# Seven in place of fourteen identity transposes ahead of the first normalised tile, in an adaptive-norm transformer block on eight cores

## The chip, the cores and the metric

The kernel runs on the 8 cores of one Trainium2 chip. Each core takes 256 of the 2 x 1024 tokens and works alone; nothing is exchanged between cores. The time is device microseconds of the slowest core.

## The reference

What is computed is one block: layer norm modulated by a row c, attention with a sliding window of 128 keys and rotary positions, a gated residual, a second modulated norm, a gated feed-forward network and a second gated residual. Cut to what matters (inputs are float32):

```python
mod = (_silu(c) @ wmod).reshape(B, 6, 1, -1)          # sa, ca, ga, sb, cb, gb: 512 values each
h = _layernorm(x) * (1 + ca) + sa
x = x + ga * attention(h, wq, wk, wv, wo)             # 32 query heads, 8 key heads of 128, window 128
h = _layernorm(x) * (1 + cb) + sb
x4 = silu(h @ w1.T + b1) * (h @ w2.T + b2)
x = x + gb * (x4 @ w3.T + b3)
```

ga and gb are kept at least 0.25 away from zero.

## The kernel before

Each core holds three tiles of 128 tokens: one of the tokens before its own (for the window) and its own two. Most products are made with three matmuls of rounded parts (helper `mm3`, lines 323 to 327: high by high, high by low, low by high). The order of work on each engine is written out by hand, one program per engine, with semaphores between them.

What stands at the start of each program matters here.

- **SP** issues the transfers in this order: three tiles of x (line 1232), then for each of the four blocks k of the hidden dimension two blocks of modulation weights (line 1236) and a quarter of the first key weights (line 1237), then further weights.
- **TensorE** (lines 435 to 470): it waits for the identity matrix (`consts`), transposes it eight times into `pY1`, which nobody reads; then it waits for the row c and spreads it over 128 partitions with one matmul (line 442); then it transposes the identity again, `WARM_UP[1]` times (line 444), also unread. Next are the transposes of the three normalised tiles (line 452, four each), which wait for `ln_norm` (tiles 0 and 1, from ScalarE) and `ln_norm_last` (tile 2, from VectorE). Then come the first key projections (line 461): for each k eight matmuls of 128x384 (in the trace each of the four heads shows as two), which wait for h of that k (`ln_act`) and for its weights.
- **ScalarE**: silu of the spread row (line 684), normalised tiles 0 and 1 (line 691), then for each k h = scale x transposed tile + offset (line 697), which waits for the transposes of the third tile (`ln_tr`) and for the modulation columns of k (`mod_one`).
- **VectorE**: statistics of the three tiles (lines 888 to 901), the reduction of each block of modulation weights with silu(c) (line 883) as it lands, in between the third normalised tile (line 921), and after each pair one added to the scale column (line 948), which signals `mod_one`.

After this the units of attention follow, 16 of them, in which TensorE makes scores, transposes, products and projections, and at the end the feed-forward network.

The lines that the change touches stand in TensorE's program:

```python
WARM_UP = (8, 14)
            for _ in range(WARM_UP[0]):
                nc.tensor.transpose(pY1[:, 0:P], ident[:], ident[:])
            pe.wait_ge(b_ones, 1)
            pe.wait_ge(c_in_s, 16)
            nc.tensor.matmul(pY0[:], ones32[0:1, :], csil[0:1, :], start=True, stop=True, skip_group_check=True).then_inc(c_bc, 1)
            for _ in range(WARM_UP[1]):
                nc.tensor.transpose(pY1[:, 0:P], ident[:], ident[:])
```

Of the kernel before, what the change touches and what calls it, by code (L numbers as in the profile page):

```python
# [92 lines left out]

NORM_FIRST = [7]

WARM_UP = (8, 14)


LATE = 7
# [47 lines left out]
def build(nc, c_in, xs_in, mods_in, wts_in, b12_in, b3_in, tabs_in, hneg_in, out):  # L147
    with ExitStack() as ctx:
# [173 lines left out]
        def _(pe):  # L322
# [113 lines left out]

            for _ in range(WARM_UP[0]):
                nc.tensor.transpose(pY1[:, 0:P], ident[:], ident[:])
# [3 lines left out]
# [3 lines that stand above are left out]
# [886 lines left out]
```

## Time and profile before

| what | value |
|---|---|
| median of 2 runs | 233.62 us (232.84 to 234.39) |
| the profiled execution's own time | 233.05 us |
| its span (core 3, the slowest; all: 229.9 to 231.2) | 231.2 us |
| TensorE busy (share of the span) | 223.9 us (97%) |
| VectorE, ScalarE, GpSimd busy | 73%, 66%, 35% |
| mean granted clock of TensorE, by core | 0.867 to 0.871 |

The span runs from a core's first to its last instruction; the time is a little longer. PE is TensorE's matmuls, PEld its weight loads, DVE VectorE, ACT ScalarE, POOL GpSimd; SPq is SyncE's queue. L444 is line 444 of the kernel.

### The profile page before, as it was taken

The numbers are of one execution on the slowest core, as the hardware profiler recorded it, in microseconds if no ns is written. First come the engines' busy times: TensorE is split into PE (matmuls) and PEld (weight loads), VectorE is DVE, ScalarE is ACT, GpSimd is POOL, SyncE is SP. The second block draws the span as 40 slices with busy tenths as digits, with TensorE's granted clock in tenths as the row PEclk, the third lists the DMA queues.
The fourth block names the chain that finished last, engine by engine and source line by source line (L and its number), as shares of the span: only waits on it lengthen the run. The fifth ranks groups of instructions, "written<-read, shape, count | busy, mean of one in ns | idle before, by whom it ended". The sixth has DMA issues, their size and how long they took to land.

```text
span 231.2 us, 4367 instructions; the slowest of 8 cores (229.9 to 231.2 us)
## 1 busy us (share of the span) xinstructions
PE 223.9 (97%) x1200; PEld 195.6 (85%) x1200; DVE 169.9 (73%) x304; ACT 151.9 (66%) x351; POOL 80.7 (35%) x83
## 2 busy tenths in 40 slices
PE   6989999999999999999999999999999999999994
PEld 3845899989989898989899898989998988777784
DVE  2678968776873787776868796758698896965844
ACT  4747865686984768667596779675864979552310
POOL 5300762254241434505041443433532333430610
PEclk9998888888888888888888888888889999999999
DMA  5999593325265442672607535360448780000002
GB/s 162 241 355 302 167 300 133 91 94 178 94 185 185 124 148 94 181 272 81 196 19 257 157 115 186 105 233 25 125 151 190 196 274 24 0 3 1 0 0 91
DMA packets 11832, 33.17 MB, mean 143 GB/s; under 512 B 1441, under 2 KB 1697, under 8 KB 11810
## 3 DMA queue, kind: packets, MB, share of 16 engines
q1 hardware_dynamic: 8928, 27.53, 37.2%
q10 hardware_dynamic: 2882, 5.38, 8.8%
q8 instruction: 10, 0.16, 0.3%
q14 instruction: 12, 0.10, 0.2%
HBM read 32.38 MB, written 0.52 MB: 142 GB/s over the span
## 4 chain that ended last, share of the span: by engine, by line
PE 91%; DMA 4%; DVE 1%; SPq 1%; issue 1%; ACT 0%; DVEq 0%; ACTq 0%
PE pP L325 11%; PE pP L326 11%; PE pP L327 11%; PE pS L390 9%; PE pY L325 8%; PE pY L327 8%; PE pY L326 8%; PE pAv L325 5%; PE pAv L327 4%; PE pAv L326 4%; DMA mod_first_oT<-wmod_blocks 4%; PE pTr L414 4%; PE pP L461 2%; PE pY L461 2%; SPq L1232 1%
## 5 line engine op out<-in xcount | busy, mean ns | idle before, releaser
L828 DVE TENSOR_TENSOR wr<-stage,wr 128x1024 fp32r<-128x1024 f32 x44 | 56.6, 1289 | 3.7 <-ACT wr L618 3.2
L1153 POOL TENSOR_SCALAR_AFFINE_SELECT pm<-pT 128x512 fp32r<-128x512 f32 x32 | 31.9, 998 | 74.7 <-ACT pT L649 52.4
L618 ACT CAST wr<-stage 128x1024 fp32r<-128x1024 f32 x44 | 46.1, 1055 | 0.1
L325 PE MATMUL pP<-hT,wr 128*128 128x256 f32 (+1 forms) x120 | 38.6, 322 | 0.0
L326 PE MATMUL pP<-hT,wr 128*128 128x256 f32 (+1 forms) x120 | 37.4, 312 | 0.0
L327 PE MATMUL pP<-hT,wr 128*128 128x256 f32 (+1 forms) x120 | 37.4, 312 | 0.0
L325 PE MATMUL pY<-wr,oT 128*128 128x512 f32 x64 | 27.2, 426 | 0.4 <-issue 0.2
L1166 POOL TENSOR_TENSOR rB<-rB,tabQ 128x512 f32<-128x512 f32 x16 | 20.5, 1283 | 17.6 <-ACT rB L629 17.4
L327 PE MATMUL pY<-wr,oT 128*128 128x512 f32 x64 | 26.6, 416 | 0.0
L326 PE MATMUL pY<-wr,oT 128*128 128x512 f32 x64 | 26.6, 416 | 0.0
L326 PEld LDWEIGHTS pP<-hT,wr 128*128 128x128 f32 x120 | 26.4, 220 | 0.0
L325 PEld LDWEIGHTS pP<-hT,wr 128*128 128x128 f32 x120 | 26.3, 219 | 0.0
L327 PEld LDWEIGHTS pP<-hT,wr 128*128 128x128 f32 x120 | 26.3, 219 | 0.0
L657 ACT ACTIVATE pr<-pS,mx 128x128 f32<-128x128 f32 x64 | 22.7, 370 | 2.3 <-DVE mx L866 2.0
L390 PE MATMUL pS<-kT,qT 128*128 128x160 f32 x128 | 23.2, 332 | 0.0
L390 PEld LDWEIGHTS pS<-kT,qT 128*128 128x128 f32 x128 | 21.7, 216 | 1.6 <-issue 0.6
L628 ACT COPY rB<-pP 64x512 f32<-64x512 f32 (+1 forms) x19 | 10.4, 549 | 16.8 <-PE pP L327 16.6
L1166 POOL TENSOR_TENSOR rB<-rB,tabK 128x384 f32<-128x384 f32 x8 | 9.4, 1174 | 27.6 <-ACT rB L629 27.6
L642 ACT CAST oT<-pAv 128x512 fp32r<-128x512 f32 x16 | 9.4, 587 | 13.2 <-PE pAv L327 13.1
L325 PEld LDWEIGHTS pY<-wr,oT 128*128 128x128 f32 x64 | 13.2, 206 | 3.2 <-issue 1.1
L327 PEld LDWEIGHTS pY<-wr,oT 128*128 128x128 f32 x64 | 13.2, 205 | 2.8
L326 PEld LDWEIGHTS pY<-wr,oT 128*128 128x128 f32 x64 | 13.2, 207 | 2.1
(214 smaller groups left out, 501.3 us busy)
## 6 DMA issues: line engine op xcount, KB each, us to landing
stage<-weight_pieces SPq DMA_DIRECT2D x44, 512.0 KB, 4.5
mod_late<-wmod_blocks ACTq DMA_DIRECT2D x16, 256.0 KB, 4.2
stage<-weight_pieces SPq DMA_DIRECT2D x4, 256.0 KB, 9.1
mod_first_oT<-wmod_blocks SPq DMA_DIRECT2D x4, 256.0 KB, 9.2
xs<-x_tiles SPq DMA_DIRECT2D x3, 256.0 KB, 3.6
mod_first_early<-wmod_blocks SPq DMA_DIRECT2D x2, 256.0 KB, 5.9
mod_first_pr<-wmod_blocks SPq DMA_DIRECT2D x2, 256.0 KB, 9.4
b_row<-b ACTq DMA_DIRECT2D x1, 512.0 KB, 8.9
```

Of the source, the lines that this page charges most:

```text
L325: nc.tensor.matmul(o, hi_l, hi_r, start=start, stop=False, skip_group_check=True)
L326: nc.tensor.matmul(o, hi_l, lo_r, start=False, stop=False, skip_group_check=True)
L327: return nc.tensor.matmul(o, lo_l, hi_r, start=False, stop=stop, skip_group_check=True)
L390: last = nc.tensor.matmul(pS[:, 256 * w + 32 * w:256 * w + 32 * w + 160], q, kT[:, g, t * P + 32 * w:t * P + 32 * w + 160], start=True, st ...
L414: last = nc.tensor.transpose(pTr[:].rearrange("p (h w q) -> p w h q", h=G, w=4)[:, i], pr[:, u % 2, i, :], ident[:].rearrange("p (h q) -> ...
L618: nc.scalar.copy(wr[:, n % RING, 0, :], stage[:, n % STAGES, :]).then_inc(w_hi, 1)
L628: nc.scalar.copy(rope_b(r, slice(0, 64))[:, 0:cols], o[64:128, 0:cols])
L642: nc.scalar.copy(flat(oT[:, u % 2, 0]), pAv[:]).then_inc(u_ohi, 1)
L657: last = nc.scalar.activation(pr[:, u % 2, i, :], pS[:, 256 * i + P * (i // 2):256 * i + P * (i // 2) + P], ACT.Exp, bias=mx[:, u % 2, i:i ...
L828: nc.vector.tensor_tensor(wr[:, n % RING, 1, :], stage[:, n % STAGES, :], wr[:, n % RING, 0, :], ALU.subtract).then_inc(w_lo, 1)
L1153: last = nc.gpsimd.affine_select(out=pm[:, part], in_=pT[:, part], compare_op=op, fill=0.0, base=0, pattern=[[0, G], [sign, P]], channel_m ...
L1166: nc.gpsimd.tensor_tensor(x, x, rope_table(name, 1), ALU.mult).then_inc(rope_sin, 1)
```

## The change

The second number of `WARM_UP` goes from 14 to 7, so line 444 issues seven transposes of the identity where it issued fourteen. Nothing else is changed.

```diff
-WARM_UP = (8, 14)
+WARM_UP = (8, 7)
```

TensorE's order at the start of its program, between the spreading of c (line 442, from `csil`) and the transposes of the normalised tiles (line 452, from `xhat`), before (-) and now (+):

```order
 L438 MATMUL pY<-ident 128x128 x8
 L442 MATMUL pY<-csil,ones 128x512
-L444 MATMUL pY<-ident 128x128 x14
+L444 MATMUL pY<-ident 128x128 x7
 L452 MATMUL pS<-ident,xhat 128x128 x2
 L452 MATMUL pTr<-ident,xhat 128x128
```

Seven of the fourteen rows between the two are gone; nothing is moved past anything else.

A little later in the same program, the transposes of the third tile and the first projections of k=0, with what they wait for, now (before, these rows are the same):

```order
L452 MATMUL pS<-ident,xhat 128x128 [waits ln_norm_last]
L452 MATMUL pS<-ident,xhat 128x128
L452 MATMUL pTr<-ident,xhat 128x128
L452 MATMUL pAv<-ident,xhat 128x128
L461 MATMUL pP<-h_50,stage 128x384 [waits ln_act,wk0_loaded0]
```

Nothing has moved here; the place is where what follows the removed rows waits for other engines. The orders of VectorE, ScalarE, GpSimd and SyncE are the same in both kernels.

## Rows read from the trace of the kernel before

**Rows 1.** All cores: span and mean granted clock of two.
```profile
core 3: 231.2 us, clock 0.871
core 4: 229.9 us, clock 0.867
```
**Rows 2.** Page, chain that ended last: share of the span by engine.
```profile
PE 91%; DMA 4%; DVE 1%; SPq 1%; issue 1%; ACT 0%; DVEq 0%; ACTq 0%
```
**Rows 3.** Waits of PE on core 3 from 20 us on: us, times, longest.
```profile
PE pY L325 <- issue: 0.2, 1, 0.2
```
**Rows 4.** Chain in order of time, core 3: start us, us, what.
```profile
3.85 9.05 DMA mod_first_oT<-wmod_blocks
...
18.60 1.57 PE pP L461 x4
```
**Rows 5.** Timeline of PE, core 3: start us, us, instruction, count [idle before].
```profile
5.96 3.25 PE L444 MATMUL pY<-ident 128*128 128x128 f32 x14
9.00 0.63 PE L452 MATMUL pS<-ident,xhat 128*128 128x128 f32 x2
...
10.26 0.27 PE L452 MATMUL pTr<-ident,xhat 128*128 128x128 f32 x1
10.37 0.27 PE L452 MATMUL pAv<-ident,xhat 128*128 128x128 f32 x1
10.48 0.38 PE L452 MATMUL pS<-ident,xhat 128*128 128x128 f32 x2
...
11.82 1.53 PE L461 MATMUL pP<-h,stage 128*128 128x384 f32 x4 [0.75 <-ACT h L697]
...
15.45 1.57 PE L461 MATMUL pP<-h,stage 128*128 128x384 f32 x4 [0.81 <-ACT h L697]
```
**Rows 6.** Timeline of ACT and DVE, core 3, same columns.
```profile
6.75 0.81 ACT L691 ACTIVATE xhat<-xs,mv 128x512 f32<-128x512 f32 x1
7.80 0.81 ACT L691 ACTIVATE xhat<-xs,mv 128x512 f32<-128x512 f32 x1 [0.24 <-DVE mv L901]
...
9.34 0.55 DVE L921 TENSOR_SCALAR xhat<-xs,mv 128x512 f32<-128x512 f32 x1 [0.51 <-POOL mv L1186]
...
10.41 0.15 DVE L948 TENSOR_SCALAR modc<-modc 128x1 f32<-128x1 f32 x1
...
10.90 0.67 ACT L697 ACTIVATE h<-pS,modc 128x384 f32<-128x384 f32 x1 [0.77 <-PE pS L452]
...
14.28 0.15 DVE L948 TENSOR_SCALAR modc<-modc 128x1 f32<-128x1 f32 x1
...
14.53 0.67 ACT L697 ACTIVATE h<-pS,modc 128x384 f32<-128x384 f32 x1 [2.35 <-DVE modc L948]
```
**Rows 7.** Stretches, core 0 (first row) and core 3: length; PE, PEld, DVE, ACT, POOL; granted clock; DMA.
```profile
16.00:18.00 2.00, 2.00 (x6) 1.11 (x6) 2.00 (x7) 1.40 (x4) 0.00 (x0) 0.82 1.05 356
...
0.00:16.00 16.00, 12.37 (x46) 8.84 (x47) 8.35 (x28) 9.07 (x15) 4.77 (x16) 1.00 0.86 251
16.00:18.00 2.00, 2.00 (x7) 1.08 (x6) 2.00 (x7) 1.21 (x4) 0.00 (x0) 0.87 0.95 300
18.00:170.00 152.00, 151.63 (x846) 137.59 (x845) 114.49 (x189) 109.64 (x258) 56.86 (x49) 0.81 0.48 155
```
**Rows 8.** Timelines of PE: core 2 (9.83, 10.07), core 0 (5.95, 11.39), core 4 (last two).
```profile
9.83 0.40 PE L452 MATMUL pS<-ident,xhat 128*128 128x128 f32 x2
10.07 0.27 PE L452 MATMUL pTr<-ident,xhat 128*128 128x128 f32 x1
...
5.95 3.25 PE L444 MATMUL pY<-ident 128*128 128x128 f32 x14
...
11.39 0.38 PE L452 MATMUL pAv<-ident,xhat 128*128 128x128 f32 x1
...
13.41 1.45 PE L461 MATMUL pY<-h,stage 128*128 128x384 f32 x4
14.70 1.45 PE L461 MATMUL pP<-h,stage 128*128 128x384 f32 x4
```

## The prediction

> **What bounds the kernel now.** I read the view of all cores first: the slowest core (3) takes 231.2 us, core 4 takes 229.9, so there are 1.3 us between them [rows 1]. The chain that ended last is 91% TensorE [rows 2]: the end moves with TensorE's work unless that engine idles somewhere. After 20 us it waits for 0.2 us in all on core 3 [rows 3], so what is lost before 20 us arrives at the end one for one, and nothing later swallows it.
>
> The first 16 us are different, and the change lies in them. The chain of core 3 goes there through a transfer of 9.05 us, from 3.85 to 12.90 [rows 4]: a block of the modulation weights for k=1. VectorE reduces it and is done at 14.28 + 0.15 = 14.43, ScalarE makes h for k=1 from 14.53, and TensorE's second group of first projections (line 461) starts at 15.45 after a wait of 0.81 us [rows 5, 6]. TensorE's own early work is not what core 3 waited for.
>
> The reader is to see two speeds of the same transposes of 128x128. The fourteen of line 444 take from 5.96 to 9.00, 0.217 us each; at line 452 two starts are 0.11 apart from 10.26 on [rows 5]. That is a factor of two, TensorE's two levels of 1.2 and 2.4 GHz, so on core 3 the clock rises at about 10.2. The column of granted clock reads 1.00 over 0 to 16 [rows 7] and does not show this step; it shows a later one, 0.87 over 16 to 18 and 0.81 from there to 170. The rise does not come at one time on all cores: core 2 has it by 9.83 (two transposes in the 0.24 to 10.07), while on core 0 the transpose at 11.39 still takes 0.38, against 0.27 at the upper level, so it comes at about 11.6 [rows 8]. There the engine had worked almost without a pause since line 444 began, at 5.95.
>
> **The change, part by part.** It takes away seven transposes of line 444: 7 x 0.217 = 1.52 us of TensorE [rows 5]. Nobody reads them; no other instruction, transfer or wait is added or moved.
>
> *What comes sooner.* TensorE is free at 9.00 - 1.52 = 7.48. The first normalised tile is ready at 6.75 + 0.81 = 7.56, the second at 7.80 + 0.81 = 8.61, the third (VectorE) at 9.34 + 0.55 = 9.89 [rows 6]. From a result to the matmul that waits for it I take 0.25, as from h (14.53 + 0.67 = 15.20) to 15.45. So the tiles' transposes start at 7.81, 8.86 and 10.14, where the last began at 10.48. h of k=0 also needs the modulation column, ready at 10.41 + 0.15 = 10.56; such a wait ended 0.1 later for k=1 (14.43 to 14.53), so h starts at 10.65 in place of 10.90, and the first projection at 11.57 in place of 11.82 [rows 5, 6]. These 0.25 us are hidden: k=0 is eight matmuls of 0.3225 us at the upper level (core 4: four from 13.41 to 14.70) [rows 8], 2.58 us, and would end at 14.15, and k=1 cannot start before 15.45. Without that cover (blocks that land early) the gain would be 0.25 here.
>
> *What goes away with the work.* Where the engine was busy from 5.96 to the third tile, it now has pauses: 0.33 before the first tile, 0.18 before the second (8.68 to 8.86), 0.41 before the third (9.73 to 10.14) and some 0.5 before the first projection (11.0 to 11.57). Unbroken work begins only at 11.57. No row shows line 461 at the lower level; doubling its 0.3225, as the transposes double, gives 0.645, and eight take 5.16 us, until 16.73. If the clock rises at a time e after 11.57, k=0 ends at 14.15 + (e - 11.57)/2. Up to e = 14.17 this is no later than 15.45 and costs core 3 nothing; from then on each us costs half a us.
>
> When does it rise? Bounds from the nearest rows: core 2 rose 3.9 us after line 444 began, core 0 about 5.6 us after [rows 8]. The same delays from 11.57 give e = 15.5 and 17.2. At 15.5, k=0 ends at 16.12, 0.67 late. At 17.2, k=0 is late by 1.28 (16.73), and the 0.47 us of k=1 at the lower level lose 1 - 0.393/0.645 = 0.39 of themselves, 0.18 more: 1.46 (0.393 is line 461 at a granted clock of 0.81, four in 1.57) [rows 4]. In the middle, e = 16.3, it is 1.07. The bound from below is a rise no later than now, at no cost.
>
> *The granted clock of 0.81.* It starts near 16.6 on core 3 (0.87 over 16 to 18) and near 16.1 on core 0 (0.82) [rows 7], although core 0's clock rose 1.4 us after core 3's: it does not follow a core's own rise. If it stays there, core 3 loses the 1.15 us that k=1 had at full speed before it, 3.6 matmuls x 0.07 = 0.25, and the sum is 1.07 + 0.25 = 1.3. If it moved by as much as the rise (6 us, to 22.6), some nineteen matmuls would run at 0.3225 in place of 0.393 and the loss would be made good: 0. I take 0.9, nearer the first, since the two cores speak for a start that does not move with a rise. The Trainium skill, "TensorE: Matmul & The Clock Gate", Part 1 under "Seeing it yourself", says that a die goes to 13/16 of the clock some 5 to 20 us after a third core begins dense matmuls; the trace agrees on the level (0.81), and by that rule the stretch would move with the late start and the sum would be nearer 0.
>
> *Other cores.* A core without a wait before k=1, as core 4 (starts at 13.41 and 14.70) [rows 8], began k=0 at about 13.41 - 1.37 = 12.04 and loses (e - 12.04)/2 from there, 2.1 us at e = 16.3; with 229.9 it would reach 232.0, under core 3's 231.2 + 1.07. The slowest core stays of core 3's kind.
>
> **Sum.** The profiled execution took 233.05, its slowest core 231.2. 233.05 + 0.9 = 233.95. The median of the two runs, 233.62, lies 0.57 above the profiled one, so the forecast is **234.5 us**, which is no change that can be told: a measurement of this kernel tells about 2% (4.7 us), and this is 0.4%.
>
> **The rivals.**
> - *The clock rises about when it did* (by 14.2). For it: transposes at the lower level still fill most of 6 to 11 us. Against it: the pauses, 0.9 us up to the third tile. Time: 233.6. Chance 0.28.
> - *The transposes do not lift the clock at all,* and the rise comes at a time of its own. For it: the rise times spread from 9.8 to 11.6 over the same program. Against it: on core 3 it came at 10.2, between two transposes, with nothing but transposes since 5.96 [rows 5]. Time: 233.6 too. Chance 0.07. The Trainium skill's page "TensorE: Matmul & The Clock Gate", "Part 4: PE-mode transpose", has this rule, that transposes do not count as busy in the same way; the rows of core 3 speak against it.
> - *A gain: the earlier start counts.* h of k=0 waited 0.77 us for the third tile's transposes [rows 6], of which 0.25 can be had before the modulation column ends it. Against it: core 3, which ends last, then waits for a transfer. It decides only if on the slowest core the blocks land early and the clock rises no later. Time: 233.62 - 0.25 = 233.4, less on cores with the column earlier. Chance 0.09.
> - *The other side: slower by over 2%.* The lower level lasts far into the projections. Past 16.73 each us at it costs 0.39; 4.7 us are reached if it lasts to 16.73 + (4.7 - 1.28)/0.39 = 25.5. Against it: from 11.57 the engine has unbroken work, and neither core 0 nor core 2 needed more than 5.6 us of that. Time: from 238.3. Chance 0.04.
>
> **How the numbers follow.** The forecast, a rise after 14.2 and within the first two groups, has 0.52; its own range is 233.6 (all made good) to 235.3 (233.62 + 1.46 + 0.25). The two runs, 232.84 and 234.39, scatter by 0.8 to each side. Downwards the range takes in the rivals at 233.4 and 233.6 with most of that scatter: 232.9. Upwards 235.3 and most of it: 236.0. Outside lie the last rival and the ends of the scatter, under 2 in 10. No case reaches 4.7 us of gain: faster 0.01; slower 0.04; same 0.95.
>
> **What would show it.** Right: line 452 starts near 7.8, with pauses before each tile, and the third tile is still 0.2 us apart; line 461's first matmuls come about 0.64 us apart on most cores, with the step to half of that between 14 and 17; the wait before k=1 on core 3 is gone; TensorE waits next to nothing after 20 us; the 0.81 stretch begins between 16 and 23. Wrong: 0.32 apart in k=0 on all cores, or 0.64 beyond k=1, or a late transfer of another block that hides the whole of it.

## The result, and the profile after

The changed kernel takes 221.39 us (median of 11 runs, 218.45 to 240.23) against 232.94 for the kernel before in the same session (10 runs, 232.46 to 239.51): the ratio is 0.9443, with a 95% interval of 0.9393 to 0.9492. It is 5.6% faster where 0.4% slower was forecast; the range (232.9 to 236.0) and the 0.95 for "same" both miss. The ratio compares undisturbed runs only, while the medians take in all: of the twelve executions of the changed kernel (the profiled one of 219.99 us among them) nine took 218.45 to 221.90, and three, in which one to three pairs of cores had a mean granted clock of 0.82 to 0.88, took 231.85, 232.49 and 240.23.

All cores of the profile after, the rows that answer to [rows 1]:

```profile
core 0: 217.2 us, clock 1.000
...
core 3: 217.4 us, clock 1.000
core 4: 215.7 us, clock 0.999
```

The mean granted clock was 0.871 on core 3 and is 1.000. In this execution the stretch of 0.81 is not shorter or later, it is absent. By stretch, core 3 (columns as in [rows 7]), to be held against the rows there:

```profile
0.00:16.00 16.00, 12.65 (x35) 7.76 (x36) 9.96 (x34) 10.12 (x17) 4.77 (x16) 1.00 0.85 247
16.00:18.00 2.00, 2.00 (x7) 1.14 (x6) 2.00 (x8) 1.15 (x3) 0.00 (x0) 1.00 1.04 393
18.00:170.00 152.00, 148.11 (x934) 132.67 (x933) 122.87 (x204) 119.47 (x285) 65.45 (x55) 1.00 0.55 172
```

And the same core of the kernel before, at the place where the stretch of 0.81 ends:

```profile
170.00:175.00 5.00, 5.00 (x34) 4.78 (x33) 3.86 (x7) 4.84 (x14) 2.88 (x3) 0.81 0.53 137
175.00:177.00 2.00, 2.00 (x12) 1.72 (x11) 1.96 (x3) 0.21 (x1) 0.47 (x1) 0.98 0.96 279
```

Before, core 3 was at 0.81 from near 16.6 to near 175.2 us, 159 us in all. Now it does 934 matmuls in the 152 us from 18 to 170 where it did 846. By an estimate from these counts the 846 would now take about 152 x 846/934 = 137.7 us, a gain of 14.3. From 170 to 175.2 the clock gives at most another 5.2 x 0.19 = 1.0. The start takes 1.26 back (below). That is 13.0 to 14.0, and the span fell by 231.2 - 217.4 = 13.8.

If all the work had followed the clock, 159 us at 0.81 would have become 159 x 0.81 = 129, a gain of 30. Half of that did not arrive, and two views show where it went. Waits of PE on core 3 from 20 us on (us in total, times, longest; the four largest), against one of 0.2 us in [rows 3]:

```profile
PE pTr L414 <- ACT pr L669: 1.2, 2, 0.7
PE pY L325 <- DVE oT L875: 1.2, 1, 1.2
PE pY L325 <- DVE wr L828: 0.5, 2, 0.4
PE pS L390 <- ACT pr L657: 0.5, 2, 0.2
```

The chain that ended last by engine (compare [rows 2]), from the page of after, which is of core 0:

```profile
PE 65%; DVE 8%; DMA 7%; issue 6%; ACT 6%; POOL 6%; ACTq 1%; DVEq 0%; POOLq 0%
```

TensorE's share of the chain falls from 91% to 65%, on core 3 too: at full clock it is no longer the only bound there. The waits in sight are only about 4 us; the larger part lies in the matmuls, which did not come 19% closer together. Matmuls of 128x256 in an unbroken run on core 3, nineteen starts apart before and twenty-one starts apart after:

```profile
60.00 0.30 PE L326 MATMUL pP<-hT,wr 128*128 128x256 f32 x1
...
62.53 0.30 PE L327 MATMUL pP<-hT,wr 128*128 128x256 f32 x1
```

```profile
57.03 0.28 PE L327 MATMUL pP<-hT,wr 128*128 128x256 f32 x1
...
59.55 0.28 PE L327 MATMUL pP<-hT,wr 128*128 128x256 f32 x1
```

From start to start that is 2.53/19 = 0.133 us at 0.81 and 2.52/21 = 0.120 at full clock, 10% less; for 128x512 it is 0.262 (63.52 to 67.45, fifteen starts apart) and 0.227 (60.76 to 64.17), 13% less. What holds these matmuls at full clock was not tried.

The start itself went nearly as forecast. PE of core 3 in order of time, after, to be held against [rows 5] (start us, us, instruction, count, idle before):

```profile
5.95 1.75 PE L444 MATMUL pY<-ident 128*128 128x128 f32 x7
7.70 0.66 PE L452 MATMUL pS<-ident,xhat 128*128 128x128 f32 x2
...
9.34 0.66 PE L452 MATMUL pS<-ident,xhat 128*128 128x128 f32 x2 [0.55 <-ACT xhat L691]
...
10.69 0.66 PE L452 MATMUL pS<-ident,xhat 128*128 128x128 f32 x2 [0.26 <-DVE xhat L921]
...
12.23 2.90 PE L461 MATMUL pP<-h,stage 128*128 128x384 f32 x4 [0.46 <-ACT h L697]
14.93 1.95 PE L461 MATMUL pY<-h,stage 128*128 128x384 f32 x4
16.71 1.45 PE L461 MATMUL pP<-h,stage 128*128 128x384 f32 x4
```

There are pauses before the second and third tile and before line 461. The first four projections take 14.93 - 12.23 = 2.70 us, 0.675 each, which is the lower level; the next four take 1.78, so the clock rises among them, near 16. k=1 starts at 16.71 without a wait, 1.26 later than the 15.45 of [rows 5]. Its h, though, was made much earlier here than the 14.53 of [rows 6] (ScalarE of core 3):

```profile
12.60 0.67 ACT L697 ACTIVATE h<-pS,modc 128x384 f32<-128x384 f32 x1
```

The transfer that core 3 had waited for landed early in this execution. At the upper level k=0 takes 2.58 us; here it takes 16.71 - 12.23 = 4.48, so the lower level cost 1.90, and nothing hid any of it.

### The profile page after: what moved, and what is told of

Read it like the earlier page. It is cut to its first block, busy times and chain, and to the rows that moved or that the text cites. A ratio compares the mean times of both kernels' runs of the same rounds, so it can differ in the third digit from the quotient of the medians.

```text
span 217.2 us, 4353 instructions; the slowest of 8 cores (214.0 to 217.4 us)
## 1 busy us (share of the span) xinstructions
PE 207.2 (95%) x1193; PEld 176.7 (81%) x1193; DVE 168.1 (77%) x304; ACT 152.0 (70%) x351; POOL 85.8 (39%) x83
## 4 chain that ended last, share of the span: by engine, by line
PE 65%; DVE 8%; DMA 7%; issue 6%; ACT 6%; POOL 6%; ACTq 1%; DVEq 0%; POOLq 0%
PE pP L325 7%; PE pP L327 7%; PE pP L326 7%; PE pY L325 6%; PE pY L327 6%; PE pY L326 6%; DMA mod_late<-wmod_blocks 5%; PE pS L390 5%; PE pAv L325 3%; PE pAv L327 3%; PE pAv L326 3%; PE pP L461 3%; PE pY L461 3%; POOL rB L1166 3%; PE pTr L414 3%
## 5 line engine op out<-in xcount | busy, mean ns | idle before, releaser
L1153 POOL TENSOR_SCALAR_AFFINE_SELECT pm<-pT 128x512 fp32r<-128x512 f32 x32 | 34.9, 1092 | 66.9 <-ACT pT L649 40.2
L828 DVE TENSOR_TENSOR wr<-stage,wr 128x1024 fp32r<-128x1024 f32 x44 | 55.8, 1270 | 2.2 <-ACT wr L618 2.0
L325 PE MATMUL pP<-hT,wr 128*128 128x256 f32 (+1 forms) x120 | 35.8, 298 | 0.4 <-DVE qT L845 0.4
L327 PE MATMUL pP<-hT,wr 128*128 128x256 f32 (+1 forms) x120 | 34.8, 290 | 0.0
L326 PE MATMUL pP<-hT,wr 128*128 128x256 f32 (+1 forms) x120 | 34.8, 290 | 0.0
L325 PE MATMUL pY<-wr,oT 128*128 128x512 f32 x64 | 25.5, 398 | 0.4 <-DVE wr L828 0.4
L326 PE MATMUL pY<-wr,oT 128*128 128x512 f32 x64 | 25.1, 392 | 0.0
L327 PE MATMUL pY<-wr,oT 128*128 128x512 f32 x64 | 25.0, 391 | 0.0
L325 PEld LDWEIGHTS pP<-hT,wr 128*128 128x128 f32 x120 | 22.9, 191 | 0.6 <-issue 0.6
L326 PEld LDWEIGHTS pP<-hT,wr 128*128 128x128 f32 x120 | 22.9, 191 | 0.0
L327 PEld LDWEIGHTS pP<-hT,wr 128*128 128x128 f32 x120 | 22.9, 191 | 0.0
L390 PE MATMUL pS<-kT,qT 128*128 128x160 f32 x128 | 20.3, 301 | 0.9 <-ACT pr L657 0.9
L390 PEld LDWEIGHTS pS<-kT,qT 128*128 128x128 f32 x128 | 18.7, 189 | 3.0 <-issue 2.1
L845 DVE TENSOR_TENSOR qT<-pP,rB 128x512 f32<-128x512 f32 x13 | 9.0, 692 | 9.0 <-POOL rB L1166 8.3
L669 ACT ACTIVATE pr<-pr,rs 128x128 f32<-128x128 f32 x44 | 14.2, 403 | 0.4 <-DVE rs L871 0.3
L325 PEld LDWEIGHTS pY<-wr,oT 128*128 128x128 f32 x64 | 12.1, 188 | 2.7 <-issue 0.6
```

What stands on the lines that cost most here:

```text
L325: nc.tensor.matmul(o, hi_l, hi_r, start=start, stop=False, skip_group_check=True)
L326: nc.tensor.matmul(o, hi_l, lo_r, start=False, stop=False, skip_group_check=True)
L327: return nc.tensor.matmul(o, lo_l, hi_r, start=False, stop=stop, skip_group_check=True)
L390: last = nc.tensor.matmul(pS[:, 256 * w + 32 * w:256 * w + 32 * w + 160], q, kT[:, g, t * P + 32 * w:t * P + 32 * w + 160], start=True, st ...
L669: last = nc.scalar.activation(pr[:, u % 2, i, :], pr[:, u % 2, i, :], ACT.Copy, scale=rs[:, u % 2, i:i + 1])
L828: nc.vector.tensor_tensor(wr[:, n % RING, 1, :], stage[:, n % STAGES, :], wr[:, n % RING, 0, :], ALU.subtract).then_inc(w_lo, 1)
```

## The experiments

The diffs are against the changed kernel. The kernel before ran beside each, and it showed that the chip is found in one of two conditions:

- **Long hold:** the kernel before takes some 233 us; nearly all cores go to 0.81, in its profile at 16 to 17 us, and stay there for some 160.
- **Short hold:** the kernel before takes 223.6 to 225.8 us in the median; all cores go to 0.81 too, but in the profiles of the kernels beside it for some 10 to 35 us the first time and 3 to 22 us when it comes again. A few executions took 235 to 241 us all the same, with mean clocks of 0.83 to 0.89 on cores 0 to 3.

The result above was measured in the long hold. The first experiments (e1 to e4) met the short one and the next (a1) the long one, on the same chip, 268 s apart, so the condition does not belong to a chip. What sets it was not found. In the long hold cores go to 0.81 by pairs (0 and 1, 2 and 3, and so on), and "pairs" below counts, over all executions, how many of the four pairs did.

**e1 to e4, in the short hold.** Four kernels were meant to tell apart the number of identity transposes at line 444, all the transposes before line 461, the pauses, and the level at which line 461 starts.

e1_spread adds the seven again, but in the later pauses:

```diff
+                for _ in range((0, 1, 2)[t]):       # ahead of the transposes of tile t
+                    nc.tensor.transpose(pY1[:, 0:P], ident[:], ident[:])
...
+            for _ in range(4):                      # ahead of line 461
+                nc.tensor.transpose(pY1[:, 0:P], ident[:], ident[:])
```

> Fourteen transposes again, but only seven in line 444; the other seven stand in TensorE's pauses: one ahead of the second tile, two ahead of the third, four ahead of the first projections. Level theory (the stretch at a granted clock of 0.81 comes when both cores of a pair begin the first projections at TensorE's upper level): the engine has few pauses, the clock rises before line 461 on most cores, 0.81 from 16 to 17 us on, 232 to 234 us. Jump theory (it comes when the engine goes from a pause straight to projections at the upper level): the pause ahead of line 461 is mostly filled, so a mean granted clock of 1.0 and 219 to 222 us. Amount theory (it comes with more early transposes): as before, 233 us.

e2_14_fill is the kernel before with six more ahead of line 461:

```diff
-WARM_UP = (8, 7)
+WARM_UP = (8, 14)
...
+            for _ in range(6):                      # ahead of line 461
+                nc.tensor.transpose(pY1[:, 0:P], ident[:], ident[:])
```

> The fourteen transposes of line 444 as before, and six more between the third tile's transposes and the first projections, where TensorE idled for 0.5 to 0.9 us. Level theory: the clock is up as before, so 0.81 as before and 232 to 234 us. Jump theory: no pause ahead of the first projections, so no 0.81, 218 to 221 us. Amount theory: 233 us.

e3_0_14 takes away the first eight in place of the seven, e4_8_0 takes away all fourteen:

```diff
-WARM_UP = (8, 7)
+WARM_UP = (0, 14)    # e3_0_14
+WARM_UP = (8, 0)     # e4_8_0
```

> The eight transposes ahead of the row of c are left out and the fourteen behind it stay: 14 in all, one less than with 8 and 7. Level and jump theories: line 444 runs as before, the clock rises at 9.7 to 11.7, ahead of the first projections, 0.81 from 16 to 17 us on, 232 to 234 us. Amount theory: as with 8 and 7, no 0.81 in most runs, 219 to 222 us.

> The eight ahead of the row of c stay, none behind it. All three theories: no core has the upper level when the first projections begin, so no 0.81 in nearly all runs (with 8 and 7, some runs had it on one pair of cores); the first projections run at the lower level to 15 to 18 us as with seven, 219 to 222 us, and fewer disturbed runs than with seven. A theory that the seven had a use for the clock would say 1 to 2 us more than with seven.

Measured: 225.99 (ratio to before 0.9989, 0.9936 to 1.0041), 225.19 (224.8 to 226.53), 227.46 (226.58 to 228.59) and 226.75 (1.0061, 1.0009 to 1.0113), with the kernel before at 225.76. In all of them every core goes to 0.81 between 17 and 22 us and is back within 36 us of that. Stretches of core 0 of e4_8_0:

```profile
18.00:20.00 2.00, 2.00 (x7) 0.89 1.02 352
20.00:40.00 20.00, 20.00 (x106) 0.81 0.73 223
40.00:60.00 20.00, 19.11 (x125) 0.93 0.33 108
60.00:90.00 30.00, 28.40 (x178) 1.00 0.47 158
```

(PE alone here: length, busy and count, granted clock, DMA.) These four tell nothing about the gain, since the long stretch that the change took away was not there to be taken.

**a1_after, in the long hold.** The changed kernel unchanged, against the kernel before: does the gain belong to the kernel or to the chip?

> The changed kernel itself beside the kernel before, on the chip that the first four experiments ran on or another; the result of each chip tells the two theories apart. Chip theory (how long and how often the granted clock stays at 0.81 is a matter of the chip, and the seven transposes decide only whether it starts at 16 us on a chip that then keeps it): where the kernel before has short stretches of 0.81 and 225 to 226 us, the changed kernel has them too, starting 1 to 4 us later, and takes 224 to 227 us. Kernel theory (the later rise of the clock prevents the stretch on any chip): mean granted clocks of 1.0 and 218 to 222 us, whatever the kernel before takes.

Measured: 221.43, 233.85, 233.86, 233.91, 233.66 and 233.5, with 10 of 24 pairs at 0.81; the kernel before 233.07, with 43 of 44 pairs. Both are needed: the condition gives a long stretch to take away, and the kernel takes it away for some pairs, in some executions for all. One pair at 0.81 is enough to make the slowest core as slow as before. The gain of the result is therefore a matter of chance: in its own series 5 of 48 pairs went to 0.81 and 9 of 12 executions had none, here only 1 of 6 had none, and the median of this series by itself (233.75) shows no gain. In the executions with a pair at 0.81 the changed kernel is 0.4 to 0.8 us above the 233.07 of the kernel before.

**b1_8_0 and b2_spread, in the long hold.** These are e4_8_0 and e1_spread again, now where they can decide. b1 makes line 461 start at the lower level as the changed kernel does; b2 has seven at line 444, as the changed kernel, but fills the pauses, so that line 461 starts at the upper level.

> Eight transposes ahead of the row of c, none behind it, again, in case the kernel before takes 233 us here (its pairs of cores at 0.81 from 16 to 175 us). Level theory (a pair goes to 0.81 when its cores begin the first projections at TensorE's upper level, and stays there): no core has risen by then, so hardly a pair goes to 0.81 in any run, 218 to 222 us in all of them, where seven transposes left 10 to 40% of the pairs at 0.81. Chance theory (any pair goes there or not by chance, whatever the start): some pair at 0.81 and 232 to 234 us in half of the runs or more.

> Seven transposes in line 444 and seven more in the pauses ahead of the second and the third tile and of the first projections, again, in case the kernel before takes 233 us here. Level theory: the clock is up when the first projections begin, so nearly all pairs at 0.81 and 232 to 234 us as before, although line 444 has only seven. Chance theory, or one in which line 444's own count matters: as the changed kernel, some runs at 219 to 222 us.

b2 takes 233.21 us, ratio to before 1.0003 (0.9989 to 1.0016), with 37 of 40 pairs at 0.81. PE of core 0 of b2_spread in order of time (its line 465 is line 461 here):

```profile
11.33 1.06 PE L459 MATMUL pY<-ident 128*128 128x128 f32 x4
12.18 1.50 PE L465 MATMUL pP<-h,stage 128*128 128x384 f32 x4
13.53 1.45 PE L465 MATMUL pY<-h,stage 128*128 128x384 f32 x4
```

The projections run at some 0.33 us each from the first on, and the clock falls to 0.81 between 16 and 18 us (0.90 over that stretch on core 0), as before. So seven in place of fourteen at line 444 are not the cause by themselves. Ahead of line 461 there are as many transposes here as before, so b2 does not tell their number from the level at which line 461 begins; e5 below does. It does show that the pause ahead of line 461 is not needed: the kernel before has one of 0.75 us on core 3 [rows 5], b2 has none on this core, and both are held.

b1 takes 233.83 us, 1.0027 (1.0012 to 1.0042), with 25 of 40 pairs at 0.81 and at least one in every execution. PE of its core 0, then its stretches:

```profile
11.75 2.90 PE L461 MATMUL pP<-h,stage 128*128 128x384 f32 x4 [0.46 <-ACT h L697]
14.44 1.57 PE L461 MATMUL pY<-h,stage 128*128 128x384 f32 x4
```

```profile
20.00:22.00 2.00, 2.00 (x8) 1.17 (x7) 1.50 (x3) 2.00 (x5) 0.00 (x0) 1.00 0.82 288
22.00:24.00 2.00, 2.00 (x8) 1.24 (x7) 2.00 (x4) 1.94 (x4) 0.33 (x1) 0.89 0.65 253
26.00:170.00 144.00, 143.94 (x826) 133.32 (x825) 108.65 (x175) 103.92 (x248) 54.87 (x49) 0.81 0.47 152
```

Its first four projections are at the lower level, and so they are on all eight cores of this profile; the stretch comes all the same, only later (near 23 us), so the level theory of the expectation misses. A start at the lower level makes the stretch rarer, it does not prevent it. The end moves with the start, from near 175.6 us on core 0 before to near 182.9.

**e5_light and e7_pause, in the long hold.** e5 has the fourteen transposes, so that the clock rises as early as before, but lightens the first group of projections: six more identity transposes, unread, ahead of each of its four heads.

```diff
-WARM_UP = (8, 7)
+WARM_UP = (8, 14)
...
                 for h in range(4):
+                    for _ in range(6 if k == 0 else 0):
+                        nc.tensor.transpose(pS[:, TOK:512], ident[:], ident[:])
```

> Fourteen transposes as before; within the first projections of k=0, six identity transposes ahead of each of the four heads, so that this group starts at the upper level but at about half the density (0.65 us of matmuls, 0.65 us of transposes in turn), and ends at about 17. Level theory (the clock must be low when the work begins): 0.81 on nearly all pairs, 233 to 235 us. Step theory (what matters is the size of the step from little work to dense work, by whatever means it is halved): most pairs stay at 1.0, 219 to 223 us.

Measured: 222.13 us (221.33 to 224.8), 0.9517 of before (0.9484 to 0.955), with 0 of 16 pairs at 0.81. PE of core 0 of e5_light in order of time (line 463 is line 461 here), and a stretch:

```profile
12.20 0.85 PE L461 MATMUL pS<-ident 128*128 128x128 f32 x6 [0.49 <-ACT h L699]
12.88 0.81 PE L463 MATMUL pP<-h,stage 128*128 128x384 f32 x2
13.53 0.82 PE L461 MATMUL pS<-ident 128*128 128x128 f32 x6
...
17.44 1.45 PE L463 MATMUL pP<-h,stage 128*128 128x384 f32 x4
```

```profile
18.00:170.00 152.00, 148.59 (x936) 133.06 (x935) 124.50 (x210) 120.42 (x285) 65.77 (x55) 1.00 0.57 175
```

The clock is at the upper level from before 12.20 on (six transposes in 0.68, 0.11 each), TensorE does not pause from there, and yet no pair goes to 0.81 at any time. On cores 3 and 7 of this profile the clock fell back to the lower level from 12.5 to 16 us; the pairs 0 and 1, 4 and 5 were at the upper level all through line 461 and were not held either. So the lower level is not needed. Nor does the number of transposes bring the stretch: e5 has the most of all. Both e5 and the changed kernel come to the full rate of projections in two steps; if the length of the second counts, a longer one should bring the stretch back, which c2 and d2 try.

e7 asks if any pause will set the stretch off later: (8, 0), and ahead of unit 5 TensorE waits while GpSimd writes a tile of constants ten times over.

```diff
-WARM_UP = (8, 7)
+WARM_UP = (8, 0)
...
+                if u == PAUSE:                      # TensorE, ahead of unit 5
+                    pe.sem_inc(pause_ask, 1)
+                    pe.wait_ge(pause_over, 10)
```

> Eight and no transposes, and ahead of the sixth unit of attention TensorE is made to wait about 2 to 4 us for ten small fills on GpSimd, so that it goes from a pause to dense work at the upper level on all cores within 1 to 2 us of each other. Step theory, with the kernel before at 233 us here: pairs go to 0.81 some 4 us after the pause and stay there, 231 to 236 us. If only the start of the program can set it off: granted clock 1.0 throughout and 2 to 4 us more than with eight and none, 221 to 225 us.

Measured: 235.6 us (234.44 to 236.28), 1.0121 (1.009 to 1.0153), with 10 of 20 pairs at 0.81. All cores of its profile:

```profile
core 0: 233.6 us, clock 0.872
...
core 4: 218.4 us, clock 1.000
core 5: 219.7 us, clock 0.992
```

Cores 0 to 3 go to 0.81 near 24 us, at the start. Cores 4 to 7, which got past the start, pause for some 3 us near 85 us and go on at the upper level afterwards; cores 5 and 6 fall to the lower level there for a moment (0.73 and 0.66 over 85 to 90 us), and no stretch of 0.81 follows, where the step theory had one some 4 us after the pause. Resuming the units after this pause does not do what the first projections do.

**c1 to c3, in the short hold.** c1 has e5's fillers in k=1 in place of k=0. c2 is the changed kernel with k=0 done twice, so that k=0 alone lasts as long as two groups (the second pass starts its sums anew, so the product is the reference's). c3 is e5 with three fillers.

```diff
+                    for _ in range(6 if k == 1 else 0):   # c1, with WARM_UP = (8, 14)
+                    for _ in range(3 if k == 0 else 0):   # c3, with WARM_UP = (8, 14)
+                        nc.tensor.transpose(pS[:, TOK:512], ident[:], ident[:])
...
-                for h in range(4):                        # c2
+                for h in [*range(4), *range(4)] if k == 0 else range(4):
```

> Fourteen transposes as before; the identity transposes (six ahead of each head) now stand in the second group of first projections (k=1), so that the group k=0 starts from a pause at the upper level at full density as before, and the dense run of line 461 is broken after about 2.6 us for about 5 us at half density. Step theory (the step from a pause to dense work at the upper level sets it off): nearly all pairs at 0.81 from 16 to 17 us on, 235 to 237 us. Duration theory (what counts is how long the two cores of a pair work densely at the upper level within line 461): few pairs or none at 0.81, 220 to 224 us.

> The changed kernel with the group k=0 of the first projections done twice (the second time over the first), so that it begins at the lower level as in the changed kernel, but after the rise of the clock some 10 us of dense work of line 461 are left, as in the kernel before, in place of 7 to 9. Step and level theories: as the changed kernel, 10 to 40% of the pairs at 0.81, some runs at 221 to 225 us. Duration theory: nearly all pairs at 0.81, from 20 to 23 us on, 234 to 237 us in every run.

> Fourteen transposes as before, and three (in place of six) identity transposes ahead of each of the four heads of k=0, at a third of the time in that group. It ends near 16, and 7.7 us of dense work follow, about as long as in the changed kernel at the upper level. Duration theory: as the changed kernel, 10 to 40% of the pairs at 0.81, undisturbed runs at 219 to 222 us. Step theory: a smaller step than before but at the upper level, so most pairs at 0.81, 233 to 235 us.

Measured, with the kernel before at 223.57: 226.36 (225.2 to 240.77), 227.86 (226.98 to 229.72) and 225.16 (224.77 to 225.61). All go to 0.81, c1 between 23.6 and 26.1 us, c2 and c3 near 20. This tells nothing about the long stretch, so c1 and c2 were run again; c3 was not.

**d1_light_k1, d2_k0_twice and d3_light_k0, in the long hold.** c1, c2 and e5 again.

> The kernel with fourteen transposes and the group k=1 at half density again, in case the kernel before takes 233 us here. Step theory: nearly all pairs at 0.81 from 16 to 17 us on and to 175 us, 235 to 237 us. Duration theory (a pair goes to 0.81 after some 4 to 7 us of unbroken dense work of line 461 at the upper level, and hardly after that stage): only the 5 us of k=2 and k=3 are left unbroken, so few pairs at 0.81, if any from 24 us on, and most runs at 220 to 224 us.

> The changed kernel with the group k=0 done twice again, in case the kernel before takes 233 us here. Step theory: as the changed kernel, 10 to 40% of the pairs at 0.81. Duration theory: the dense work at the upper level is as long as in the kernel before, so nearly all pairs at 0.81, from 20 to 23 us on, 235 to 238 us in every run.

> Fourteen transposes and the group k=0 at half density again, to see whether it holds: where the kernel before takes 233 us, no pair at 0.81 in nearly all runs and 221 to 224 us (both theories); where the kernel before has short stretches of 0.81 and takes 223 to 226 us, it has them too, later by 4 us, and takes 0 to 3 us more than the kernel before.

The kernel before takes 233.12 us, with 24 of 28 pairs at 0.81. d3 takes 222.36 (220.85 to 223.79), 0.9532 (0.945 to 0.9614), 0 of 16 pairs: with e5, 0 of 32. d2 takes 229.69 (222.6, 236.75, 235.97, 223.41), 5 of 16 pairs, none of them in its profile. PE of its core 2:

```profile
11.97 2.90 PE L461 MATMUL pP<-h,stage 128*128 128x384 f32 x4 [0.46 <-ACT h L697]
14.66 2.05 PE L461 MATMUL pY<-h,stage 128*128 128x384 f32 x4
...
25.58 1.45 PE L461 MATMUL pY<-h,stage 128*128 128x384 f32 x4
```

That core does projections without a pause from 11.97 to 26.6, the last 10 us of them at the upper level, and keeps its clock at 1.000. Core 0 of the same profile goes from a pause to full projections at the upper level, as the cores of the kernel before do, and stays in them for 13 us:

```profile
11.50 1.53 PE L461 MATMUL pP<-h,stage 128*128 128x384 f32 x4 [0.91 <-ACT h L697]
```

It is not held either (0.998), and its partner, core 1, began line 461 at the lower level; with cores 3 and 2 it is the same. So neither the length of the unbroken run, on which the duration theory goes, nor a start at the upper level on one core sets the stretch off by itself. It may depend on what both cores of a pair do; that was not tried.

d1 takes 235.33 (220.6 to 235.41), 7 of 16 pairs, where the step theory had nearly all and the duration theory few. All cores of its profile:

```profile
core 1: 217.7 us, clock 1.000
core 2: 233.3 us, clock 0.871
...
core 5: 232.8 us, clock 0.871
core 6: 215.8 us, clock 1.000
```

Two pairs (2 and 3, 4 and 5) are held and two are not, in one execution of one program, and one of each sits on either die. With k=1 lightened and k=0 full, nearly half of the pairs are held, at 17 to 18 us (0.95 over 16 to 18 on core 2, 0.81 from 18 on); with k=0 lightened, none.

**f1 to f3, in the short hold.** The changed kernel, e5 with four fillers, and the changed kernel with four fillers in k=1.

```diff
+                    for _ in range(4 if k == 0 else 0):   # f2, with WARM_UP = (8, 14)
+                    for _ in range(4 if k == 1 else 0):   # f3, WARM_UP as changed
+                        nc.tensor.transpose(pS[:, TOK:512], ident[:], ident[:])
```

> The changed kernel once more, beside two candidates for a better one. Where the kernel before takes 233 us: 10 to 40% of the pairs at 0.81 (step theory: it begins the first projections at the lower level, which lowers the chance but does not end it), so runs at 219 to 222 us and runs at 232 to 234. Where the kernel before has short stretches of 0.81 and takes 223 to 226 us, the changed kernel has them too and takes 0 to 3 us more.

> Fourteen transposes, four in place of six identity transposes ahead of each head of k=0. Where the kernel before takes 233 us: hardly a pair at 0.81 and 220 to 223 us, a little less than with six (0.9 us fewer transposes); if four are too few, some runs at 234 us.

> The changed kernel with four identity transposes ahead of each head of the group k=1, into whose time the rise of the clock falls. Where the kernel before takes 233 us: step theory has fewer pairs at 0.81 than the changed kernel beside it, 0 to 20%, and undisturbed runs 1 to 2 us above those of the changed kernel, 221 to 223 us; if the density after the rise plays no part, 10 to 40% of the pairs as in the changed kernel.

Measured, with the kernel before at 225.29 (224.59 to 225.44): 226.96 (225.87 to 235.51), 227.52 (226.16 to 228.93) and 227.97 (226.69 to 239.32). All go to 0.81, the changed kernel from 19.5 to 22.2 us. Stretches of its core 0:

```profile
18.00:20.00 2.00, 2.00 (x8) 1.21 (x7) 1.67 (x7) 1.61 (x4) 0.00 (x0) 1.00 1.02 333
20.00:22.00 2.00, 2.00 (x6) 1.07 (x6) 1.64 (x3) 1.13 (x2) 0.00 (x0) 0.88 0.91 265
24.00:60.00 36.00, 34.86 (x213) 31.45 (x211) 26.47 (x37) 25.18 (x53) 16.49 (x13) 0.90 0.45 151
```

Where no long stretch is there to be lost, the changed kernel is slower, by 226.96 - 225.29 = 1.67 us in the median, and neither filler makes it faster. That this is the cost of the start alone is not shown, since short stretches of 0.81 come and go in both kernels.

**The runs in the long hold together:**

| kernel | start of line 461 | pairs at 0.81 | median us |
|---|---|---|---|
| before (beside a1, b1 to e7, d1 to d3) | full, upper level | 140 of 148 | 233.07 to 233.12 |
| b2_spread | full, upper level | 37 of 40 | 233.21 |
| b1_8_0 | full, lower level | 25 of 40 | 233.83 |
| e7_pause (pause at unit 5) | full, lower level | 10 of 20 | 235.6 |
| d1_light_k1 | full k=0, upper level, lighter k=1 | 7 of 16 | 235.33 |
| d2_k0_twice | full, lower level on six of eight cores, k=0 twice | 5 of 16 | 229.69 |
| a1, the changed kernel again | full, lower level on six of eight cores | 10 of 24 | 233.75 |
| changed, the series of the result | full, lower level on seven of eight cores | 5 of 48 | 221.39 |
| e5 and d3 | lighter k=0, upper level on most cores | 0 of 32 | 222.13 and 222.36 |

The level is that of the profiled executions. Between 5 of 16 and 25 of 40 the rows cannot be told apart with safety, and the two series of the changed kernel differ from each other as much as such rows do. Clear are the ends: nearly all pairs with a full start at the upper level, none with a lighter k=0.

## Why the prediction missed

**The step that failed** is the one on the granted clock of 0.81: "If it stays there, core 3 loses the 1.15 us that k=1 had at full speed before it ... If it moved by as much as the rise ... 0. I take 0.9". Both its ends take for granted that the stretch comes, and ask only when. The runs show a third end: that it does not come at all. Whether it comes is decided in the first projections. By the table, two full groups, at the upper level from the first, bring it on nearly every pair (b2, before); a start at the lower level, as this change gives it to most cores, makes it rarer, by an amount that differs between kernels; lightening the first group removed it (e5, d3). In the profiles of the long hold a pair that got past the start kept its full clock to the end but for moments at the lower level, also through a pause (e7). The change was worth about 14 us in the executions in which no pair was caught. "No case reaches 4.7 us of gain" followed from that step. The end at which a later stretch makes the loss good does not hold either: in b1 the stretch began some 7 us later on core 0 and ended some 7 us later.

The row that could have warned was read and used for the opposite: the stretch began at 16.1 on core 0 and near 16.6 on core 3, "although core 0's clock rose 1.4 us after core 3's: it does not follow a core's own rise". Both cores had by then been in line 461 at the upper level for 3.8 and 4.8 us, a wait before k=1 included; that what came before could decide whether it comes was not weighed. And a loss of 19% in TensorE's clock over 159 us, on a chain that is 91% TensorE, was the largest sum in the profile; it deserved a rival with a price, even a small chance of half of 30 us.

The Trainium skill's page "TensorE: Matmul & The Clock Gate", Part 1 under "Seeing it yourself", has a die go to 13/16 some 5 to 20 us after a third core starts dense matmuls, for as long as the load lasts. The level agrees (0.81), and so does a start some us into the dense work (16 to 24 us, line 461 from 12). The runs here do not agree with the die: pairs are held apart (d1). Nor is it sure to come: on nearly the same load it came in 140 of 148 pairs, in 15 of 72 or in none. Nor does it last as long as the load: on core 3 of the kernel before it ended near 175.2, and from 177 to 229 us TensorE was busy for 50.9 of 52 us at a granted clock of 1.00.

**The direct part was right in kind, and in size partly by luck.** Seven transposes of 0.217 us from 5.95 end near the 7.48 of the forecast. The tiles' transposes began at 7.70, 9.34 and 10.69 against 7.81, 8.86 and 10.14, the last two half a us later, since VectorE had waited 0.8 us for the third tile of x; line 461 began at 12.23 against 11.57, with 0.675 us per projection against 0.645. The rise came near 16 on core 3, between the 15.5 and 17.2 of the forecast. k=1 began 1.26 us later than before, against 1.07 in the middle of 0.67 to 1.46. But the forecast got there with a k=1 that cannot start before 15.45, and in this execution it could have: the wait was gone because its transfer came early, not only because k=0 ended late. The 1.26 is 0.41 of later start and 1.90 of lower level, less the 1.05 us between the end of k=0 at 11.82 + 2.58 = 14.40 and 15.45 that core 3 had waited before. Where the stretch did come, the forecast was near: b1 is 1.0027 of before, 0.6 us, and the caught executions of a1 are 0.4 to 0.8 above, against the 0.9 of the sum.

**"What is lost before 20 us arrives at the end one for one"** held only while TensorE was the one bound. With the clock at 1.00 it waits for 4 us after 20 and its chain share is 65% on the two slowest cores; together with the matmuls that came only 10 to 13% closer, the gain in clock arrived by half.

**The rivals.** The rise came about as before on one core alone: core 7 started line 461 at 11.34 at 0.34 us each. That transposes do not lift the clock, and the rise has a time of its own, does not fit: with seven fewer the rise moved from 10.2 to near 16 on core 3, and in e5 the clock is up at 12.20 on core 0 after nothing but transposes since 5.95. The small gain by the earlier start did not come: h of k=0 was later, not sooner. That the tiles came later need not be the change's doing: e5, with all fourteen transposes, began the first group on core 0 at 12.20 too. The rival of over 2% slower was not met: the lower level ended inside k=0 on all eight cores of the profile.

**Still open:** what sets the long or the short hold; what ends a stretch after some 160 us; why kernels that begin line 461 at the lower level range from 5 of 48 to 25 of 40, and the changed kernel from 5 of 48 to 10 of 24; how the two cores of a pair act together (of the eight pairs of the kernel before that were not held, six have one core with a mean clock of 0.982 to 0.992, which in the profiles of e5 and d3 is a fall to the lower level near 13 us; where it lay in these executions was not seen); and whether e5's fillers help by being lighter work or by their data, the identity. Each would need runs that were not made.

## What to carry to other kernels

Look in the profile for where the granted clock falls and what TensorE did just before; if it stays down for long, that stretch is a cost that an early change can switch off or on, far more than the few us of the edit itself. A warm-up that brings all cores to the upper level just before dense work is not always free: in the long hold it paid for a start faster by 1 to 2 us with some 14 us of lower clock, while lighter work in the first dense group (e5) kept both the early rise and the full clock; in the short hold the kernel with the full warm-up was the faster one. And always run the kernel before beside, since the same chip gave 225.8 and 233.1 us for it within five minutes.

## What was not expected of the hardware

- The 0.81 stretch is held by pairs of cores, not by dies: in d1, cores 2 to 5 had a mean clock of 0.868 to 0.871 and the others 1.000.
- In the long hold it lasts 159 to 164 us in every profile in which it comes, from a start at 16 to 24 us, and it ends while TensorE is as busy as before (the execution of 240.23 us, which has no profile, had one pair at 0.82 in the mean, so there it lasted longer); in the short hold it lasts some 10 to 35 us the first time.
- Over 0 to 16 us the view by stretches reads a granted clock of 1.00 although the matmuls there run mostly at the lower of the two levels; only the times of single matmuls tell that. A later fall to that level it does show (e7).
- With the granted clock at 1.00 in place of 0.81, matmuls of 128x256 in an unbroken run came 0.120 us apart in place of 0.133, 10% closer and not 19%; those of 128x512 came 13% closer.
